# A three-layer graph attention network: exponentials behind the last gelu of a step, sums of scores one chunk sooner, VectorE's work in another order

## The chip, the cores and the metric

The kernel runs on one core of a Trainium2 chip. Five engines of that core work side by side: TensorE (PE) multiplies matrices, VectorE (DVE) and ScalarE (ACT) work on elements, GpSimd (POOL) does too, and SyncE (SP) issues transfers. Each runs its own list of instructions in order and waits for the others on semaphores. The metric is the device time of one execution in microseconds (us), here the median of three runs.

## What is computed

64 graphs of 128 nodes with 256 features pass through three layers. The reference, cut to what matters:

```python
h = maximum(layernorm(x), 0)                     # per node, over 256 features
for l in range(3):
    si, sj = h @ attn_w[l, :d], h @ attn_w[l, d:]
    scores = leaky(si[:, :, None] + sj[:, None, :] + attn_b[l])   # slope 0.2
    attn = softmax(where(adj + eye > 0, scores, -inf))
    agg = attn @ h
    r = layernorm(h + agg) * g1 + beta1
    ff = gelu(r @ W1[l] + b1[l]) @ W2[l] + b2[l]                  # 256 -> 1024 -> 256
    h = layernorm(r + ff) * g2 + beta2
out = x + h
```

The large products are made from high and low parts: each operand is split into hi (rounded) and lo (the rest), and hi*hi + hi*lo + lo*hi is summed.

## The kernel before

The work is cut into **steps**. A step takes one group of four graphs (512 node columns) through one layer; there are 16 groups and 3 layers, so 48 steps. Within a step the hidden 1024 features are eight **chunks** c = 0 to 7. On TensorE chunk c is W1 (6 matmuls of 512 columns into a PSUM buffer U with two slots), and two chunks later W2 (12 matmuls of 256 columns into F). Between them ScalarE runs gelu twice on U, once into G and once, rounded, into Ghi; the low part Glo = G - Ghi is a subtraction by VectorE (chunks 1 to 6) or GpSimd (chunks 0 and 7, `POOL_CHUNKS`). gelu c waits for Glo c-2, since G has two slots; W1 of chunk c waits for gelu c-2, since U has two; W2 of chunk c waits for Glo c.

Around the chunks of group n in a step, each engine does work of other groups, in an order written out by hand in its `body`: of `nxt` (n+1) the first layernorm and its transposes, of `far` (n+2) the exponentials and the aggregate, of `last` (n+3) the scores, of `prev` (n-1) the second layernorm, and in layer 0 the input of a new group (n+4). Functions that the change moves:

- On ScalarE: `exps` (four exponentials of the scores `t` with `negm` as bias; their sums go to `den`), `features` (the input's relu), `store_sj` and `load_sj` (a row of scores goes to DRAM and comes back spread over all partitions into `t`), `add_si` (sums of scores: `t` + si). `copy_eT` copies the transposed exponentials; `affine_h` makes hT and Hhi. Gelu and the exponential need different activation tables, so a table load stands at each change between them.
- On VectorE: `reciprocal` of `den`, `residual` (r = T * rden + xs), `statistics1` and `aggregate1`, `dots` (si and sj of a later group), `residual2`, `statistics2`, `aggregate2`, `centre2` and `finish2` (second layernorm), `h_rows` (two instructions on 1024 columns), `copy_s`, `mask_leaky_max` (mask added, leaky step, maxima `negm`), and for a new group `statistics0`, `aggregate0`, `mask`, `minus_mean`.
- On GpSimd: `rstd` (variance to 1/sqrt), `split_h` (Hlo, two halves), and in layer 2 `output` (adds the input to the result).

There is one `t`, one `e`, one `den`, one `r`, one `rs0`. Each layer's steps run in a hardware loop, two steps a turn, with some steps written out at its head and tail: in layer 0 eight steps are looped, in layers 1 and 2 twelve. In the body of before, VectorE's order is this:

```python
split_g by chunk; c == 0: reciprocal, residual, statistics1, dots, aggregate1, dots, residual2, statistics2
c == 2: aggregate2, centre2, statistics0    c == 3: aggregate0, mask, finish2
c == 4: minus_mean, h_rows, copy_s          c == 7: mask_leaky_max
```

## Time and profile before

| | |
|---|---|
| median of 3 runs | 1387.15 us (1383.18 to 1387.34) |
| the profiled execution | 1387.07 us, its span 1385.3 us |
| PE busy | 1257.4 us, 91% of the span |
| DVE busy | 1240.7 us, 90% |
| ACT busy | 1060.9 us, 77% |
| POOL busy | 533.8 us, 39% |
| mean granted TensorE clock | 0.989 |

Two engines are busy for nine tenths of the span. Matmuls are pipelined, so a busy PE can still lose time between its matmuls; what a stretch costs is read from where an instruction starts and the next one starts. An instruction that is held back inside its engine counts as busy too, so a duration is to be compared with the shortest one of its kind.

### The profile page before, as it was taken

The numbers are of one execution on the slowest core, as the hardware profiler recorded it, in microseconds if no ns is written. First come the engines' busy times: TensorE is split into PE (matmuls) and PEld (weight loads), VectorE is DVE, ScalarE is ACT, GpSimd is POOL, SyncE is SP. The second block draws the span as 40 slices with busy tenths as digits, with TensorE's granted clock in tenths as the row PEclk, the third lists the DMA queues.
The fourth block names the chain that finished last, engine by engine and source line by source line (L and its number), as shares of the span: only waits on it lengthen the run. The fifth ranks groups of instructions, "written<-read, shape, count | busy, mean of one in ns | idle before, by whom it ended". The sixth has DMA issues, their size and how long they took to land.

```text
span 1385.3 us, 26720 instructions
## 1 busy us (share of the span) xinstructions
PE 1257.4 (91%) x7880; PEld 1115.3 (81%) x7880; DVE 1240.7 (90%) x2963; ACT 1060.9 (77%) x1950; POOL 533.8 (39%) x541
## 2 busy tenths in 40 slices
PE   1499998999999999999999999999999999999997
PEld 1388887888888888888888888888888887888896
DVE  5789989999899899988988998999999999999985
ACT  3678788788787888778777878788787878777863
POOL 3334333343343333333333333333443544454452
PEclk9999999999999999999999999999999999999999
DMA  6111110111210003000000000000111121112112
GB/s 183 53 32 40 54 32 30 30 38 43 67 43 8 17 9 111 17 8 8 8 15 8 8 8 15 9 9 17 39 39 38 45 68 38 42 43 67 38 32 77
DMA packets 58475, 51.32 MB, mean 37 GB/s; under 512 B 13616, under 2 KB 51376, under 8 KB 58416
## 3 DMA queue, kind: packets, MB, share of 16 engines
q1 hardware_dynamic: 44880, 38.17, 9.1%
q10 hardware_dynamic: 13536, 12.42, 3.1%
q8 instruction: 30, 0.49, 0.1%
q14 instruction: 29, 0.24, 0.1%
HBM read 42.09 MB, written 8.48 MB: 37 GB/s over the span
## 4 chain that ended last, share of the span: by engine, by line
PE 37%; DVE 30%; ACT 15%; issue 13%; DVEq 2%; DMA 1%; ACTq 1%; POOL 0%
PE F L926 17%; PE U L901 16%; DVE t L618 5%; DVE junk L575 5%; ACT t L433 4%; DVE st L643 4%; DVE st L682 3%; DVE t L614 3%; DVE F L676 3%; PE T L885 3%; DVE r L636 2%; ACT G L491 2%; ACT Ghi L493 2%; DVE Glo L654 2%; ACT eT L450 1%
## 5 line engine op out<-in xcount | busy, mean ns | idle before, releaser
L926 PE MATMUL F<-W2hi,Ghi 128*128 128x256 f32 x1536 | 448.6, 292 | 49.1 <-DVE Glo L654 44.9
L491 ACT ACTIVATE G<-U,b1c 128x512 f32<-128x512 f32 x384 | 265.1, 690 | 252.5 <-PE U L901 214.0
L926 PE MATMUL F<-W2lo,Ghi 128*128 128x256 f32 x1536 | 430.7, 280 | 0.0
L926 PE MATMUL F<-W2hi,Glo 128*128 128x256 f32 x1536 | 430.4, 280 | 0.0
L926 PEld LDWEIGHTS F<-W2hi,Ghi 128*128 128x128 f32 x1536 | 291.6, 190 | 80.0 <-DVE Glo L654 51.7
L926 PEld LDWEIGHTS F<-W2lo,Ghi 128*128 128x128 f32 x1536 | 291.9, 190 | 11.8
L926 PEld LDWEIGHTS F<-W2hi,Glo 128*128 128x128 f32 x1536 | 291.7, 190 | 0.0
L901 PE MATMUL U<-Hhi,W1hi 128*128 128x512 f32 x768 | 250.5, 408 | 28.9 <-ACT Ghi L493 28.9
L654 DVE TENSOR_TENSOR Glo<-G,Ghi 128x512 fp32r<-128x512 f32 x288 | 244.2, 862 | 26.7 <-ACT Ghi L493 23.7
L493 ACT ACTIVATE Ghi<-U,b1c 128x512 fp32r<-128x512 f32 x384 | 264.6, 689 | 0.0
L362 POOL TENSOR_TENSOR Glo<-G,Ghi 128x512 fp32r<-128x512 f32 x96 | 127.7, 1330 | 305.1 <-ACT Ghi L493 305.1
L901 PE MATMUL U<-Hlo,W1hi 128*128 128x512 f32 x768 | 241.8, 397 | 0.0
L901 PE MATMUL U<-Hhi,W1lo 128*128 128x512 f32 x768 | 241.7, 396 | 0.0
L357 POOL TENSOR_TENSOR Hlo<-hT,Hhi 128x512 fp32r<-128x512 f32 x96 | 177.9, 1869 | 163.5 <-ACT Hhi L466 158.0
L901 PEld LDWEIGHTS U<-Hlo,W1hi 128*128 128x128 f32 x768 | 146.0, 190 | 33.1
L901 PEld LDWEIGHTS U<-Hhi,W1lo 128*128 128x128 f32 x768 | 145.8, 190 | 32.7
L575 DVE SCALAR_TENSOR_TENSOR junk<-xs,rows 128x256 bf16<-128x256 f32 x384 | 143.4, 428 | 18.2 <-DVE st L643 11.8
L901 PEld LDWEIGHTS U<-Hhi,W1hi 128*128 128x128 f32 x768 | 118.1, 191 | 38.1 <-ACT Ghi L493 32.5
L324 POOL TENSOR_TENSOR ve<-mv,epsc 128x4 f32<-128x4 f32 x63 | 18.1, 287 | 242.8 <-DVE mv L687 196.6
L420 ACT ACTIVATE e<-t,negm 128x128 f32<-128x128 f32 x192 | 98.5, 515 | 11.1 <-DVE negm L621 10.5
L456 ACT ACTIVATE r<-r,nmr,rs 128x256 f32<-128x256 f32 x192 | 99.6, 606 | 6.0 <-POOL nmr L337 6.0
L876 PE MATMUL T<-xs,eT 128*128 (+1 forms) x384 | 95.4, 393 | 1.7 <-ACT eT L450 1.5
(67 smaller groups left out, 1845.0 us busy)
## 6 DMA issues: line engine op xcount, KB each, us to landing
xin<-in_x_dram SPq DMA_DIRECT2D x32, 512.0 KB, 3.8
t<-sj_dram ACTq DMA_DIRECT2D x46, 256.0 KB, 3.1
out_dram<-xs SPq DMA_DIRECT2D x15, 512.0 KB, 4.6
adjin<-in_adj_dram SPq DMA_DIRECT2D x16, 256.0 KB, 3.8
W1raw<-in_L_gnn_W_dram SPq DMA_DIRECT2D x3, 1024.0 KB, 7.4
W2raw<-in_L_gnn_W_dram SPq DMA_DIRECT2D x3, 1024.0 KB, 9.7
rows<-in_L_gnn_attn_w_dram SPq DMA_DIRECT2D x3, 256.0 KB, 5.1
rows<-in_L_gnn_g_dram SPq DMA_DIRECT2D x6, 128.0 KB, 4.7
```

What stands on the lines that cost most here:

```text
L357: nc.gpsimd.tensor_tensor(Hlo[p][:, k, :], hT[:, k, :], Hhi[p][:, k, :].bitcast(F32), ALU.subtract).then_inc(h_lo, 1)
L362: nc.gpsimd.tensor_tensor(Glo[c % 4][:, :], G[:, c % 2, :], Ghi[c % 4][:, :].bitcast(F32), ALU.subtract).then_inc(glo_pool, 1)
L420: nc.scalar.activation(e[:, q, :], t[:, :, q], ACT.Exp, bias=negm[:, q:q + 1], accum_out=den[:, q:q + 1]).then_inc(exp_done, 1)
L456: nc.scalar.activation(r[:, q, :], r[:, q, :], ACT.Identity, bias=nmr1[:, q:q + 1], scale=rs1[:, q:q + 1]).then_inc(n1_done, 1)
L491: nc.scalar.activation(G[:, c % 2, :], U[:, c % 2, :], ACT.Gelu, bias=b1c[:, l, c:c + 1]).then_inc(gelu_done, 1)
L493: nc.scalar.activation(Ghi[c % 4][:, :], U[:, c % 2, :], ACT.Gelu, bias=b1c[:, l, c:c + 1]).then_inc(gelu_done, 1)
L575: nc.vector.scalar_tensor_tensor(out=junk[:, k % 2, :], in0=xs[:, g, q, :], scalar=1.0, in1=row(l, a), op0=ALU.mult, op1=ALU.mult, accum_o ...
L618: nc.vector.scalar_tensor_tensor(out=t[:, :, :], in0=t[:, :, :], scalar=SLOPE, in1=t[:, :, :], op0=ALU.mult, op1=ALU.max).then_inc(max_ste ...
L654: nc.vector.tensor_tensor(Glo[c % 4][:, :], G[:, c % 2, :], Ghi[c % 4][:, :].bitcast(F32), ALU.subtract).then_inc(glo_ready, 1)
L876: last = nc.tensor.matmul(T[:, q // PER, (q % PER) * D:(q % PER + 1) * D], eT[:, q, :], xs[:, g, q, :], start=True, stop=True, skip_group_ ...
L901: last = nc.tensor.matmul(U[:, c % 2, :], w[:, k, cols], h[:, k, :], start=(at_ == 0), stop=(at_ == len(pairs) - 1))
L926: last = nc.tensor.matmul(F[:, p, b, d0:d0 + D], g[:, toks], w[:, c, :], start=(c == 0 and q % PER == 0 and at_ == 0), stop=(c == KH - 1 a ...
```

## The change

ScalarE: `exps` of a group moves from behind gelu 0 of one step to behind gelu 7 of the step before (but for the first group, which has none before it); `features` moves from chunk 5 to chunk 3; `load_sj` stands in front of `affine_h`, no longer behind it; `add_si` moves from chunk 6 to chunk 5. VectorE: `mask_leaky_max` is cut into `mask_scores` (chunk 5) and `leaky_max` (chunk 6); `reciprocal` moves to chunk 4 of the step before; `residual2` goes to chunk 1, `statistics2` to 2, `aggregate2` and `h_rows` to 3, `centre2` and `finish2` to 4; the new group's pieces move up by a chunk, but for `mask`, which goes from 3 to 4. GpSimd: the two `rstd` change places. No instruction is added or removed in the loops. The diff, without its repeated prologue calls:

```diff
@@ -383,10 +383,10 @@
                 split_g(at(l, i, 0), 0)
                 if nxt is not None:
                     rstd1(nxt)
+                if input_group(l, i, 4) is not None:
+                    rstd(input_group(l, i, 4), mv0, in_mv, ve0, rs0, in_rs)
                 if prev is not None:
                     rstd(prev, mv2, mv2_done, ve2, rs2, rs2_steps)
-                if input_group(l, i, 4) is not None:
-                    rstd(input_group(l, i, 4), mv0, in_mv, ve0, rs0, in_rs)
                 if nxt is not None:
                     split_h(nxt, 1 - p)
                 if prev is not None and layer(l, i, -1) == L - 1:
@@ -515,7 +515,7 @@
                 n, nxt, far, last = at(l, i, 0), at(l, i, 1), at(l, i, 2), at(l, i, 3)
                 for c in range(KH):
                     gelu(n, l, c)
-                    if c == 0 and far is not None:
+                    if c == 0 and l == 0 and isinstance(i, int) and i == 0:
                         exps(far)
                     if c == 1:
                         if last_of_layer(l, i):
@@ -524,16 +524,19 @@
                             w2_hi_part(l, 4, 5)
                     if c == 2 and nxt is not None:
                         normalise1(nxt)
-                    if c == 3 and last is not None:
-                        store_sj(last, group(l, i, 3))
+                    if c == 3:
+                        if last is not None:
+                            store_sj(last, group(l, i, 3))
+                        if input_group(l, i, 4) is not None:
+                            features(input_group(l, i, 4))
                     if c == 4:
+                        if last is not None:
+                            load_sj(last)
                         if nxt is not None:
                             affine_h(nxt, layer(l, i, 1), 1 - p)
+                    if c == 5:
                         if last is not None:
-                            load_sj(last)
-                    if c == 5:
-                        if input_group(l, i, 4) is not None:
-                            features(input_group(l, i, 4))
+                            add_si(last, 1 - p)
                         if last_of_layer(l, i):
                             w1_hi_part(l + 1, 2, 5)
                         if first_of_layer(l, i):
@@ -541,13 +544,14 @@
                     if c == 6:
                         if far is not None:
                             copy_eT(far)
-                        if last is not None:
-                            add_si(last, 1 - p)
                         if last_of_layer(l, i):
                             w1_hi_part(l + 1, 5, 7)
-                    if c == KH - 1 and last_of_layer(l, i):
-                        w1_hi_part(l + 1, 7, KH)
-                        w2_hi_part(l + 1, 0, 4)
+                    if c == KH - 1:
+                        if last is not None:
+                            exps(last)
+                        if last_of_layer(l, i):
+                            w1_hi_part(l + 1, 7, KH)
+                            w2_hi_part(l + 1, 0, 4)
 
             steps(act, body)
             for q in range(1, GPI, 2):
@@ -606,7 +610,7 @@
                 after(dve, t_ready, GPI * (n - 1))
                 nc.vector.tensor_scalar(ssc[:, p, :], sij[:, g, 0:GPI], ab[:, l:l + 1], None, ALU.add).then_inc(s_copied, 1)
 
-            def mask_leaky_max(n, g, l):
+            def mask_scores(n, g, l):
 
                 if l == 0:
                     dve.wait_ge(mask_done, n + 1)
@@ -614,6 +618,9 @@
                 nc.vector.scalar_tensor_tensor(out=t[:, :, :], in0=masked[:, g, :, :].rearrange("p q j -> p j q"),
                                                scalar=-BIG, in1=t[:, :, :], op0=ALU.mult,
                                                op1=ALU.add).then_inc(max_steps, 1)
+
+            def leaky_max(n):
+
                 dve.wait_ge(max_steps, 3 * n + 1)
                 nc.vector.scalar_tensor_tensor(out=t[:, :, :], in0=t[:, :, :], scalar=SLOPE, in1=t[:, :, :],
                                                op0=ALU.mult, op1=ALU.max).then_inc(max_steps, 1)
@@ -750,21 +759,23 @@
             minus_mean(3)
             dve.wait_ge(cb_ready, 2)
             h_rows(0, 0, 0)
-            mask_leaky_max(2, 2, 0)
+            mask_scores(2, 2, 0)
+            leaky_max(2)
 
             def body(l, i, p):
                 n, nxt, far, last, prev = at(l, i, 0), at(l, i, 1), at(l, i, 2), at(l, i, 3), at(l, i, -1)
                 new = input_group(l, i, 4)
                 for c in range(KH):
-                    if c == 2 and prev is not None:
+                    if c == 3 and prev is not None:
                         dve.wait_ge(bn2, GPI * (prev + 1))
-                    if c == 3 and new is not None:
+                    if c == 2 and new is not None:
                         dve.wait_ge(in_bn, GPI * (new + 1))
                     if c not in POOL_CHUNKS:
                         split_g(n, c)
                     if c == 0:
+                        if l == 0 and isinstance(i, int) and i == 0:
+                            reciprocal(nxt)
                         if nxt is not None:
-                            reciprocal(nxt)
                             residual(nxt, group(l, i, 1))
                             statistics1(nxt)
                             dve.wait_ge(bn1, GPI * (nxt + 1))
@@ -778,44 +789,53 @@
                             dots(last, group(l, i, 3), layer(l, i, 3), range(1, GPI))
                         if first_of_layer(l, i):
                             w2_lo(l, 0, 4)
+                    if c == 1:
+                        if new is not None:
+                            statistics0(new)
                         if prev is not None:
                             residual2(prev, 1 - p)
+                    if c == 2:
+                        if new is not None:
+                            aggregate0(new)
+                        if prev is not None:
                             statistics2(prev, 1 - p)
-                    if c == 2:
-                        if prev is not None:
-                            aggregate2(prev)
-                            centre2(prev, group(l, i, -1), 1 - p, layer(l, i, -1))
-                        if new is not None:
-                            statistics0(new)
                         if last_of_layer(l, i):
                             w1_lo(l + 1, 0, 2)
                         if first_of_layer(l, i):
                             w2_lo(l, 4, 5)
-                    if c == 3:
-                        if new is not None:
-                            aggregate0(new)
-                            mask(new)
-                        if prev is not None:
-                            finish2(prev, group(l, i, -1), layer(l, i, -1))
-                    if c == 4:
                         if new is not None:
                             minus_mean(new)
+                    if c == 3:
+                        if prev is not None:
+                            aggregate2(prev)
                         if l == 1 and isinstance(i, int) and i == ITEMS - 1:
                             dve.wait_ge(cb_ready, L)
                         if nxt is not None:
                             h_rows(nxt, 1 - p, layer(l, i, 1))
                         if last is not None:
                             copy_s(last, group(l, i, 3), 1 - p, layer(l, i, 3))
+                    if c == 4:
+                        if far is not None:
+                            reciprocal(far)
+                        if prev is not None:
+                            centre2(prev, group(l, i, -1), 1 - p, layer(l, i, -1))
+                        if new is not None:
+                            mask(new)
+                        if prev is not None:
+                            finish2(prev, group(l, i, -1), layer(l, i, -1))
                     if c == 5:
                         if last_of_layer(l, i):
                             w1_lo(l + 1, 2, 5)
                         if first_of_layer(l, i):
                             w2_lo(l, 5, KH)
-                    if c == KH - 1:
+                        if last is not None:
+                            mask_scores(last, group(l, i, 3), layer(l, i, 3))
+                    if c == 6:
+                        if last is not None:
+                            leaky_max(last)
                         if l == 1 and isinstance(i, int) and i == ITEMS - 2:
                             add_rows(2)
-                        if last is not None:
-                            mask_leaky_max(last, group(l, i, 3), layer(l, i, 3))
+                    if c == KH - 1:
                         if last_of_layer(l, i):
                             w1_lo(l + 1, 5, 7)
 
```

## Rows read from the trace of the kernel before

**Rows 1.** Busy time in the loops of layers 0, 1 and 2 (us, each engine's busy time, instructions, clock).

```profile
142.60:378.50 235.90, 215.51 (x1314) 189.47 (x1313) 214.09 (x545) 186.06 (x344) 93.33 (x97) 0.96 0.12 36
567.10:867.90 300.80, 283.71 (x1807) 252.58 (x1807) 269.91 (x639) 233.74 (x429) 101.75 (x110) 1.00 0.03 10
1001.10:1302.90 301.80, 283.90 (x1806) 252.72 (x1805) 286.99 (x639) 233.84 (x429) 132.81 (x121) 1.00 0.15 48
```

**Rows 2.** Waits in layer 1's loop: total us, times, longest.

```profile
PEld F L926 <- DVE Glo L654: 15.4, 11, 1.5
```

**Rows 3.** Timeline of PE in one step of layer 1 (start, duration, line, operation).

```profile
621.82 0.63 PE L901 MATMUL U<-Hhi,W1hi 128*128 128x512 f32 x2
...
628.73 0.28 PE L926 MATMUL F<-W2hi,Ghi 128*128 128x256 f32 x1
...
630.85 0.73 PE L901 MATMUL U<-Hhi,W1hi 128*128 128x512 f32 x2 [0.57 <-ACT Ghi L493]
...
633.38 0.39 PE L926 MATMUL F<-W2hi,Ghi 128*128 128x256 f32 x1 [0.87 <-DVE Glo L654]
```

**Rows 4.** The chain that ended last, one piece of it: start, us, what.

```profile
663.88 1.40 PE F L926 x12
```

**Rows 5.** Timeline of ACT in the same step of layer 1.

```profile
617.30 1.77 ACT L433 ACTIVATE t<-t,ssc 128x128 f32<-128x128 f32 x4
...
623.50 0.69 ACT L491 ACTIVATE G<-U,b1c 128x512 f32<-128x512 f32 x1 [3.27 <-PE U L901]
...
624.78 1.28 ACT L420 ACT_TABLE_LOAD   x1
...
629.53 0.69 ACT L491 ACTIVATE G<-U,b1c 128x512 f32<-128x512 f32 x1
...
638.35 0.78 ACT L466 ACTIVATE hT<-T,be1c,g1c 128x512 f32<-128x512 f32 x1 [0.51 <-PE T L885]
...
641.01 0.70 ACT L491 ACTIVATE G<-U,b1c 128x512 f32<-128x512 f32 x1
```

**Rows 6.** Timeline of DVE in the same step of layer 1.

```profile
619.22 1.06 DVE L614 SCALAR_TENSOR_TENSOR t<-masked,t 128x512 f32<-128x512 f32 x1 [1.54 <-ACT t L433]
...
623.75 1.66 DVE L636 SCALAR_TENSOR_TENSOR r<-T,rden,xs 128x256 f32<-128x256 f32 x4 [0.43 <-DVE rden L626]
...
630.05 1.23 DVE L676 TENSOR_TENSOR F<-F,hres 128x1024 f32<-128x1024 f32 x1
...
632.66 1.27 DVE L654 TENSOR_TENSOR Glo<-G,Ghi 128x512 fp32r<-128x512 f32 x2
```

**Rows 7.** Groups by line and form in layer 1's loop: busy us, mean ns, idle before.

```profile
L654 DVE TENSOR_TENSOR Glo<-G,Ghi 128x512 fp32r<-128x512 f32 x66 | 52.1, 803 | 3.9 <-ACT Ghi L493 3.3
...
L618 DVE SCALAR_TENSOR_TENSOR t<-t 128x512 f32<-128x512 f32 x12 | 21.8, 1820 | 0.4
...
L607 DVE TENSOR_SCALAR ssc<-sij,ab 128x4 f32 x11 | 13.9, 1259 | 0.0
```

**Rows 8.** Timeline of DVE in layer 0, a `copy_s` with GpSimd idle.

```profile
226.14 0.22 DVE L607 TENSOR_SCALAR ssc<-sij,ab 128x4 f32 x1
```

**Rows 9.** Timeline of DVE in an unrolled step of layer 1.

```profile
919.10 0.69 DVE L618 SCALAR_TENSOR_TENSOR t<-t 128x512 f32<-128x512 f32 x1
...
924.05 1.25 DVE L575 SCALAR_TENSOR_TENSOR junk<-xs,rows 128x256 bf16<-128x256 f32 x1
```

**Rows 10.** Timeline of POOL in the same step of layer 1.

```profile
624.84 1.29 POOL L362 TENSOR_TENSOR Glo<-G,Ghi 128x512 fp32r<-128x512 f32 x1 [3.25 <-ACT Ghi L493]
...
639.87 3.57 POOL L357 TENSOR_TENSOR Hlo<-hT,Hhi 128x512 fp32r<-128x512 f32 x2 [4.29 <-ACT Hhi L466]
```

**Rows 11.** Timeline of DVE in layer 2's loop.

```profile
1051.16 2.54 DVE L654 TENSOR_TENSOR Glo<-G,Ghi 128x512 fp32r<-128x512 f32 x1 [0.27 <-ACT Ghi L493]
```

**Rows 12.** Timeline of POOL in layer 2's loop.

```profile
1050.30 2.85 POOL L379 TENSOR_TENSOR xs<-xs,xin 128x1024 f32 x1
```

**Rows 13.** DMA issues on the page: KB each, us from issue to landing.

```profile
t<-sj_dram ACTq DMA_DIRECT2D x46, 256.0 KB, 3.1
```

More of the change, by code:

```diff
@@ L729, in _ @@
             mask(1)
-            mask_leaky_max(0, 0, 0)
+            mask_scores(0, 0, 0)
+            leaky_max(0)
             minus_mean(1)
@@ L741, in _ @@
             minus_mean(2)
-            mask_leaky_max(1, 1, 0)
+            mask_scores(1, 1, 0)
+            leaky_max(1)
             dots(2, 2, 0)
```

## Prediction

> **What bounds the kernel now.** I read the busy time by stretch first, then the waits of one stretch, then one step engine by engine. A step (one group of four graphs through one layer) has 164 matmuls, so the three looped stretches of [rows 1] hold 8, 11 and 11 steps: 29.49 us a step in layer 0, 27.35 in layer 1, 27.44 in layer 2. All three are over what TensorE needs. One chunk of W2 takes 1.40 us [rows 4]. In [rows 3] the chunk that starts at 628.73 is followed at 630.85 by the next (2.12) and that one at 633.38 (2.53), so 0.72 + 1.13 = 1.85 us are lost there; 27.35 - 1.85 = 25.5 is **TensorE's floor** for a step. The cause stands in [rows 2]: 15.4 us in 11 steps waiting for a low part Glo of VectorE. In [rows 5] ScalarE runs gelu 0 at 623.50, then a table load at 624.78, four exponentials and another load, and gelu 1 starts only at 629.53: 4.75 us between the two gelus. VectorE meanwhile does residual, statistics and dots from 623.75, residual2 and statistics2 from 630.05, all in one piece, and Glo 1 starts at 632.66 [rows 6]. So the third W1 chunk after the step's start waits for gelu 1, and W2's chunk 1 for Glo 1. Near the step's end VectorE waits for the sums of scores, 1.54 us ahead of the mask at 619.22 [rows 6].
>
> VectorE is the second limit. It is busy 269.91 / 11 = 24.54 us a step in layer 1, 286.99 / 11 = 26.09 in layer 2, 214.09 / 8 = 26.76 in layer 0 [rows 1]. Part of it is not work: it is **held by GpSimd**. The leaky step takes 1.82 us [rows 7] where 0.69 is its clean time [rows 9]; copy_s 1.26 [rows 7] against 0.22 [rows 8]; the six Glo average 0.803 [rows 7], clean 0.68 (two in 1.27, overlapping, [rows 6]). That is 1.13 + 1.04 + 0.74 = 2.9, so VectorE's clean work is about 21.65 us a step, with some 0.4 of short waits 22.05.
>
> **The change part by part.** *Exponentials behind gelu 7.* The same four exponentials and two loads, 4.75 us, now stand between gelu 7 and the next gelu 0. Lay the step from the first matmul of W1 (621.82, [rows 3]) as zero, without TensorE's stalls. The affine passes start at 638.35 - 621.82 - 1.85 = 14.7 and take 2.66 (638.35 to 641.01, [rows 5]): gelu 5 from 17.3 to 18.5. The sums of scores, now right behind it, take 1.68 (617.30, [rows 5]) to 20.1; gelu 6 and copy_eT to 21.8; gelu 7 waits for its U: the W1 chunk 7 starts some 20.7 in, and gelu starts 1.68 after its chunk (621.82 to 623.50), so 22.4 to 23.7. Then 4.75: gelu 0 at 28.45, which is 3.0 in the next step instead of 1.68, and done at 4.3. TensorE needs that for W1's chunk 2, four chunks in, at 5.5. So in layer 1 the move costs TensorE nothing, with 1.2 us of cover; beyond that each us that ScalarE is late is a us of the step. The new wait is here: the exponentials wait for VectorE's maxima with gelu 0 queued behind them, and TensorE behind gelu 0.
>
> *Sums one chunk sooner.* They need sj back from DRAM. The load takes 3.1 us [rows 13]; issued about when gelu 4 starts (12.8 in) it lands near 16, and the sums begin at 18.5: hidden, 2.5 us of cover. The store that it waits for keeps its place. The sums now delay gelu 6 by 1.7 and with it copy_eT, done at 21.8, while the aggregate starts at 22.1: 0.3 of cover.
>
> *VectorE's spreading.* Nothing is added or removed but the order. Glo 1 no longer stands behind residual2 and statistics2, 2.6 us (630.05 to 632.66, [rows 6]). By the schedule finish2 ends at 20.2. Glo 5, mask, Glo 6, leaky step and maxima follow: the two Glo take 1.3, the rest 619.22 to 623.15 (the reciprocal and the wait behind it, 0.6, lie ahead of 623.75) less the 1.13 for which the leaky step is held, 2.8 [rows 6]. The maxima are done at 24.4, ahead of the exponentials' start at 25.0. The step's first piece, residual, statistics and dots, takes 6.3 (623.75 to 630.05) and so ends 5.5 in the next step, or 6.9 where it is held (below). Glo 1 follows, needed at 9.7. residual2, statistics2, h_rows, centre2 and finish2 fit between the later Glos, each over 2 us ahead of the W2 chunk that needs it. So the 1.85 us of stalls go in layer 1.
>
> *New collisions with GpSimd.* What is held changes place. (a) Glo 0 on GpSimd (1.29 us, [rows 10]) now falls on the dots, as it does in the unrolled step of [rows 9], where a dot took 1.25 instead of 0.42. I charge its whole 1.29. (b) GpSimd's Hlo halves fell on copy_s and Glo 5 (3.57 us for the two at 639.87, [rows 10]); now on Glo 4, centre2 and finish2. No row shows finish2 beside Hlo. Bounds: 0 (they fall on centre2, which reads PSUM and one SBUF operand) to 2 x 1.29 = 2.6. I take 0.9, one of the halves on finish2 and partly over, since by the schedule Hlo starts at 16.0 and 17.3 and centre2 lies from 16.1 to 17.7. (c) Glo 7 on GpSimd fell on the leaky step (1.13). It starts when gelu 7 is done, 23.8; in layer 1 the leaky step now lies from 22.6 to 23.3 and only the maxima, with one operand, beside it: 0. Where VectorE is late it stays, 1.29. (d) In layer 2 GpSimd adds the input to the output, 2.85 us [rows 12], and held Glo 6 for 2.54 [rows 11]. It waits for finish2, which moves from chunk 3 to chunk 4, and so always lands on Glo 5, mask and Glo 6: 2.4 to 2.85.
>
> For (b) the rows show only that a dot and a Glo, both with two SBUF operands, are held. By the Trainium skill (SBUF - State Buffer, Who interferes with whom) any VectorE instruction with two SBUF inputs contends with a GpSimd one that reads SBUF, and one waits for the whole of the other; finish2 has two. By that rule the upper bound of 2.6 holds wherever both halves meet such work, and layer 1 would stand near 26; no row shows this for finish2.
>
> *Sum by layer.* Layer 1: 22.05 + 1.29 + 0.9 = 24.2, under the floor, so the step is **25.5**: 11 x (27.35 - 25.5) = -20 us. Layer 2: 24.2 + 1.29 (Glo 7) + 2.4 = **27.9**, VectorE bound: 11 x (27.9 - 27.44) = +5; from 26.6 to 29 by the bounds. Layer 0: the new group's work is 26.76 - 24.54 = 2.2 more, and minus_mean now waits for GpSimd's rstd behind statistics2, some 0.4: 22.05 + 2.2 + 0.4 + 3 x 1.29 = **28.5**: 8 x (28.5 - 29.49) = -8. There features stands ahead of gelu 4 and waits for minus_mean, so gelu 4 to 6 come 2 to 3 us later; VectorE, later still, hides that. The granted clock of 0.96 in this stretch [rows 1] (the slower of the levels 1.2 and 2.4 GHz for a short part of it, after stalls) I leave: TensorE waits for VectorE there. Of the steps outside these stretches, five have neither a new group nor weights to split; I give each 0.7, -4; the rest, head and tail, 0. GpSimd's swap of rstd is in the order in which its inputs now come and costs nothing. SyncE's loads of the next group wait for features and mask; the mask moves one chunk later and the statistics that need the load one sooner, which leaves them over half a step. Together -20 + 5 - 8 - 4 = -27. The profiled execution is 1387.07, its span 1385.3; the median of the runs, 1387.15, is the same within 0.1. 1387 - 27 = **1360 us**.
>
> **The rivals.** *Most collisions miss* (faster still). If Glo 7 falls on the maxima or on residual in layers 0 and 2 also, these are at 27.2 and 26.6: 8 x 2.3 + 11 x 0.84 + 20 + 4 = 52, so **1335**. For it: VectorE alternates, and 0.7 us earlier is enough. Against: layer 2's output addition puts GpSimd and VectorE just into step.
> *The exponentials hold ScalarE* (slower). The mechanism: both Hlo halves meet two-operand work and Glo 7 the leaky step in every layer, VectorE's maxima come late, the exponentials hold gelu 0, and TensorE stalls at W1's chunk 2. VectorE's step is then 22.05 + 1.29 + 2.6 + 1.29 = 27.2 in layer 1, 29.6 in layer 2, 22.05 + 2.6 + 5.2 = 29.9 in layer 0: -2 + 24 + 3 = +25, **1412**. It decides from the point at which VectorE's load passes 27.4. For it: in the kernel before nearly 5 us a step are held in layer 2 (26.09 - 21.65 = 4.4). Against: in layer 1 copy_s and the leaky step leave GpSimd's way.
> *The gain is given back* (no change). Layer 1 wins its 20, but layer 2 loses 12 (28.5 a step) and layer 0 some 8 (30.5) because gelu 4 behind features is late: **1387**.
>
> **How the numbers follow.** Forecast 0.52, most collisions miss 0.22, given back 0.11, slower 0.15. The forecast's own range, with layer 2 at 27.4 to 28.4 and layer 0 at 27.9 to 29.1, is 1350 to 1371. The range for 8 in 10 takes in the faster rival with its bounds and part of the way to no change: 1325 to 1386. A difference of 0.3%, 4 us, is about what a measurement tells from none. Faster 0.74, same 0.11, slower 0.15.
>
> **What would show it.** Right: in layer 1's loop steps of 25.4 to 25.7, no TensorE wait for Glo, exponentials right behind gelu 7 without a wait for the maxima, a dot held over 1 us in each step; in layer 2 gelu 0 or the exponentials waiting for VectorE and steps near 27.9; in layer 0 steps near 28.5. Wrong: a wait of TensorE for copy_eT or for gelu 0 in layer 1, finish2 never held, or layer 2 below 27.

## The result, and the profile after

The changed kernel takes **1316.96 us** (median of 4 runs, 1316.62 to 1318.26) where the kernel before takes 1386.8 (1383.18 to 1387.34): a ratio of **0.950, 95% interval 0.9486 to 0.9521**. The forecast was 1360 with a range of 1325 to 1386; the gain is 70 us, not 27. The profiled execution took 1316.7 us, its span 1314.7.

Busy time in the loops of layers 0, 1 and 2, each from the first W1 matmul of a step to the first one 8, 11 and 11 steps later; columns as in [rows 1]:

```profile
137.70:345.80 208.10, 204.17 (x1315) 183.29 (x1314) 204.34 (x545) 185.30 (x346) 95.97 (x96) 1.00 0.15 45
526.20:804.10 277.90, 277.90 (x1807) 252.98 (x1806) 246.96 (x639) 235.44 (x430) 117.55 (x110) 1.00 0.04 11
933.70:1230.30 296.60, 282.50 (x1806) 252.79 (x1806) 286.21 (x639) 235.44 (x429) 155.56 (x122) 1.00 0.16 48
```

A step takes 26.01, 25.26 and 26.97 us, before 29.49, 27.35 and 27.44. In layer 1 TensorE is busy for all of 277.90: it has reached its floor. In layers 0 and 2 it is not, and VectorE is busy for 25.54 and 26.02 us of the step. The 70.6 us by which the span is shorter, split at the same steps of the two traces:

| stretch | forecast | measured |
|---|---|---|
| loop of layer 0, 8 steps | -8 | -27.8 |
| loop of layer 1, 11 steps | -20 | -22.9 |
| loop of layer 2, 11 steps | +5 | -5.2 |
| the other steps, head and tail | -4 | -14.7 |

**Layer 1.** In the step that starts at 627.3, ScalarE first, then VectorE, then GpSimd (start, duration, line, operation). L491 is gelu, L420 the exponentials; on VectorE L661 is Glo, L611 `copy_s`, L708 `finish2`, L625 the leaky step; on GpSimd L326 is `rstd`'s power, L357 Hlo, L362 Glo 7:

```profile
630.42 0.69 ACT L491 ACTIVATE G<-U,b1c 128x512 f32<-128x512 f32 x1
...
650.94 1.28 ACT L420 ACT_TABLE_LOAD   x1
652.24 0.52 ACT L420 ACTIVATE e<-t,negm 128x128 f32<-128x128 f32 x1
```

```profile
633.00 0.91 DVE L661 TENSOR_TENSOR Glo<-G,Ghi 128x512 fp32r<-128x512 f32 x1 [0.80 <-ACT Ghi L493]
...
642.05 0.22 DVE L611 TENSOR_SCALAR ssc<-sij,ab 128x4 f32 x1
...
644.42 2.72 DVE L708 SCALAR_TENSOR_TENSOR xs<-xs,rs,rows 128x256 f32 x4
...
649.29 0.68 DVE L625 SCALAR_TENSOR_TENSOR t<-t 128x512 f32<-128x512 f32 x1
650.01 1.09 DVE L628 TENSOR_REDUCE negm<-t 128x4 f32<-128x512 f32 x1
```

```profile
641.01 1.99 POOL L326 TENSOR_TENSOR rs<-ve,mhalf 128x4 f32<-128x4 f32 x1
643.26 2.80 POOL L357 TENSOR_TENSOR Hlo<-hT,Hhi 128x512 fp32r<-128x512 f32 x2 [0.26 <-ACT Hhi L466]
651.00 1.29 POOL L362 TENSOR_TENSOR Glo<-G,Ghi 128x512 fp32r<-128x512 f32 x1 [4.94 <-ACT Ghi L493]
```

`finish2` in the kernel before, for comparison:

```profile
636.37 1.67 DVE L701 SCALAR_TENSOR_TENSOR xs<-xs,rs,rows 128x256 f32 x4
```

This answers [rows 2], [rows 5] and [rows 6]. Gelu 0 comes 3.1 us into the step and holds nobody up. The maxima (650.01 to 651.10) are done before the table load ends, so the exponentials start right behind it. VectorE now waits for gelu (0.80 ahead of Glo 1), not TensorE for VectorE: the 15.4 us of [rows 2] have no line any more. What GpSimd holds has moved: `copy_s` and the leaky step are clean, and one half of Hlo falls on `finish2` (2.72 for four, 1.67 clean).

**Layer 0.** The first W1 matmul of a step, then VectorE from 241.04 on and GpSimd (L579 is a dot, L597 `minus_mean`, L362 Glo 0 or Glo 7), and ScalarE's waits for `minus_mean` in the whole loop (total, times, longest):

```profile
241.87 0.40 PE L921 MATMUL U<-Hhi,W1hi 128*128 128x512 f32 x1
```

```profile
246.30 1.51 DVE L579 SCALAR_TENSOR_TENSOR junk<-xs,rows 128x256 bf16<-128x256 f32 x1
...
253.83 0.17 DVE L597 SCALAR_TENSOR_TENSOR nmr<-mv,rs 128x4 f32<-128x4 f32 x1
...
260.53 2.70 DVE L708 SCALAR_TENSOR_TENSOR xs<-xs,rs,rows 128x256 f32 x4
...
265.31 0.68 DVE L625 SCALAR_TENSOR_TENSOR t<-t 128x512 f32<-128x512 f32 x1
```

```profile
246.18 1.34 POOL L362 TENSOR_TENSOR Glo<-G,Ghi 128x512 fp32r<-128x512 f32 x1 [5.04 <-ACT Ghi L493]
...
265.73 1.41 POOL L362 TENSOR_TENSOR Glo<-G,Ghi 128x512 fp32r<-128x512 f32 x1 [3.97 <-ACT Ghi L493]
```

```profile
ACT xs L411 <- DVE nmr L597: 5.9, 8, 0.9
```

Two holds of the forecast are there, a dot (1.51 for 0.42) and one half on `finish2`. The third is not: the leaky step begins 0.42 us ahead of Glo 7 and stays clean. VectorE's only wait in this step is 0.30 us, so it sets the length (the run with extra work below tests this). The time reaches TensorE through `minus_mean`: `features` waits 0.74 us a step for it, gelu 6 and `copy_eT` come after, and TensorE's one wait in this loop is for eT, 0.49 us a step.

**Layer 2.** VectorE, GpSimd and ScalarE in one step (L379 is the output addition), then TensorE's weight loads in the whole loop (waited for: total, times, longest):

```profile
1156.48 1.51 DVE L579 SCALAR_TENSOR_TENSOR junk<-xs,rows 128x256 bf16<-128x256 f32 x1
...
1168.78 2.58 DVE L708 SCALAR_TENSOR_TENSOR xs<-xs,rs,rows 128x256 f32 x4
...
1172.90 2.81 DVE L661 TENSOR_TENSOR Glo<-G,Ghi 128x512 fp32r<-128x512 f32 x1
1175.63 1.78 DVE L625 SCALAR_TENSOR_TENSOR t<-t 128x512 f32<-128x512 f32 x1
```

```profile
1171.65 3.51 POOL L379 TENSOR_TENSOR xs<-xs,xin 128x1024 f32 x1 [1.76 <-DVE xs L708]
1175.12 1.74 POOL L362 TENSOR_TENSOR Glo<-G,Ghi 128x512 fp32r<-128x512 f32 x1
```

```profile
1151.54 0.53 ACT L420 ACTIVATE e<-t,negm 128x128 f32<-128x128 f32 x1 [2.57 <-DVE negm L628]
```

```profile
PEld U L921 <- ACT Ghi L493: 16.3, 11, 1.6
```

The output addition holds Glo 6 (2.81 for 0.68, as in [rows 11, 12]); Glo 7 stands behind it on GpSimd and so still meets the leaky step (1.78, before 1.82 in layer 1 [rows 7]). The maxima come late, the exponentials wait 2.57 us for them with gelu 0 behind, and TensorE waits 1.5 us a step for gelu 0. That is the chain that the rival "the exponentials hold ScalarE" described; here it costs 1.7 us a step over TensorE's floor.

### The profile page after: what moved, and what is told of

It is laid out like the page before. It is cut to its first block, busy times and chain, and to the rows that moved or that the text cites. A ratio compares the mean times of both kernels' runs of the same rounds, so it can differ in the third digit from the quotient of the medians.

```text
span 1314.7 us, 26720 instructions
## 1 busy us (share of the span) xinstructions
PE 1232.6 (94%) x7880; PEld 1108.4 (84%) x7880; DVE 1187.1 (90%) x2963; ACT 1064.8 (81%) x1950; POOL 591.7 (45%) x541
## 4 chain that ended last, share of the span: by engine, by line
PE 42%; issue 23%; POOL 12%; DVE 12%; ACT 7%; DMA 1%; ACTq 1%; DVEq 1%; POOLq 1%; SPq 0%
PE F L946 19%; PE U L921 18%; PE T L896 3%; POOL xs L379 3%; POOL rs L326 2%; POOL Glo L362 2%; POOL Hlo L357 2%; DVE xs L708 2%; POOL rs L335 2%; PE T L905 1%; DVE xs L700 1%; ACT G L491 1%; ACT Ghi L493 1%; DVE hres L672 1%; DVE junk L579 1%
## 5 line engine op out<-in xcount | busy, mean ns | idle before, releaser
L946 PE MATMUL F<-W2hi,Ghi 128*128 128x256 f32 x1536 | 443.7, 289 | 3.8 <-DVE W2lo L721 3.0
L491 ACT ACTIVATE G<-U,b1c 128x512 f32<-128x512 f32 x384 | 265.9, 692 | 132.7 <-PE U L921 129.7
L362 POOL TENSOR_TENSOR Glo<-G,Ghi 128x512 fp32r<-128x512 f32 x96 | 136.2, 1419 | 404.3 <-ACT Ghi L493 404.3
L661 DVE TENSOR_TENSOR Glo<-G,Ghi 128x512 fp32r<-128x512 f32 x288 | 225.4, 783 | 74.1 <-ACT Ghi L493 73.8
L921 PE MATMUL U<-Hhi,W1hi 128*128 128x512 f32 x768 | 245.4, 401 | 20.6 <-ACT Ghi L493 20.4
L579 DVE SCALAR_TENSOR_TENSOR junk<-xs,rows 128x256 bf16<-128x256 f32 x384 | 171.6, 502 | 18.6 <-DVE st L650 11.8
L324 POOL TENSOR_TENSOR ve<-mv,epsc 128x4 f32<-128x4 f32 x63 | 54.6, 866 | 225.8 <-DVE mv L694 181.4
L357 POOL TENSOR_TENSOR Hlo<-hT,Hhi 128x512 fp32r<-128x512 f32 x96 | 132.3, 1387 | 22.4 <-ACT Hhi L466 20.5
L420 ACT ACTIVATE e<-t,negm 128x128 f32<-128x128 f32 x192 | 98.3, 515 | 43.6 <-DVE negm L628 43.3
L708 DVE SCALAR_TENSOR_TENSOR xs<-xs,rs,rows 128x256 f32 (+1 forms) x188 | 126.0, 728 | 0.0
```

What stands on the lines that cost most here:

```text
L324: nc.gpsimd.tensor_tensor(ve[:, :], mv[:, :, 1], epsc[:, :], ALU.add).then_inc(steps_sem, 1)
L357: nc.gpsimd.tensor_tensor(Hlo[p][:, k, :], hT[:, k, :], Hhi[p][:, k, :].bitcast(F32), ALU.subtract).then_inc(h_lo, 1)
L362: nc.gpsimd.tensor_tensor(Glo[c % 4][:, :], G[:, c % 2, :], Ghi[c % 4][:, :].bitcast(F32), ALU.subtract).then_inc(glo_pool, 1)
L420: nc.scalar.activation(e[:, q, :], t[:, :, q], ACT.Exp, bias=negm[:, q:q + 1], accum_out=den[:, q:q + 1]).then_inc(exp_done, 1)
L491: nc.scalar.activation(G[:, c % 2, :], U[:, c % 2, :], ACT.Gelu, bias=b1c[:, l, c:c + 1]).then_inc(gelu_done, 1)
L579: nc.vector.scalar_tensor_tensor(out=junk[:, k % 2, :], in0=xs[:, g, q, :], scalar=1.0, in1=row(l, a), op0=ALU.mult, op1=ALU.mult, accum_o ...
```

## The experiments

Step times are lengths of the three loops over 8, 11 and 11 steps. Ratios are against the kernel before, run on the same chip beside each. Diffs are against the changed kernel, but for `e3_exps_only`, which is against the kernel before.

| kernel | us | ratio, 95% | layer 0 | layer 1 | layer 2 |
|---|---|---|---|---|---|
| before | 1386.8 | 1 | 29.49 | 27.35 | 27.44 |
| changed | 1316.96 | 0.950 (0.9486 to 0.9521) | 26.01 | 25.26 | 26.97 |
| e4_spread_only | 1332.88 | 0.962 (0.9588 to 0.9644) | 26.54 | 26.10 | 26.23 |
| e1_exps_back | 1351.87 | 0.975 (0.9725 to 0.9781) | 28.45 | 26.12 | 26.32 |
| e2_sums_back | 1365.39 | 0.985 (0.9822 to 0.9879) | 27.99 | 26.76 | 26.93 |
| e3_exps_only | 1402.25 | 1.012 (1.0087 to 1.0146) | 29.16 | 27.80 | 27.95 |
| e5_extra_dve | 1334.74 | 0.963 (0.9612 to 0.9652) | 27.00 | 25.26 | 27.44 |
| e6_no_output | 1296.27 | 0.935 (0.9336 to 0.9373) | 26.02 | 25.26 | 25.26 |
| e7_out_moved | 1297.47 | 0.936 (0.9345 to 0.9377) | 26.02 | 25.26 | 25.34 |
| e9_feat_back | 1331.39 | 0.961 (0.9564 to 0.9647) | 27.01 | 25.26 | 26.99 |
| e8_exps_feat_back | 1347.36 | 0.972 (0.9678 to 0.9764) | 27.91 | 26.12 | 26.31 |

**The spreading alone.** VectorE and GpSimd in the new order, ScalarE in the old one:

```diff
# ScalarE
-c == 0 and first step: exps(far)
+c == 0:  exps(far)
-c == 3:  features(new)        c == 4: load_sj(last) ahead of affine_h
-c == 5:  add_si(last)         c == 7: exps(last)
+c == 4:  load_sj(last) behind affine_h
+c == 5:  features(new)        c == 6: add_si(last) behind copy_eT
# VectorE
-c == 4:  reciprocal(far)
+c == 0:  reciprocal(nxt)
```

> VectorE's and GpSimd's order of the changed kernel (with the reciprocal at the step's head), with ScalarE's order of the kernel before: exponentials behind gelu 0, sums in chunk 6, features in chunk 5. Theory (the spreading carries more than half of the gain): Glo 1 no longer late, only the wait for gelu 1 stays: layer 1 near 26.1, layer 0 26.5 to 27, layer 2 near 27: 1335 to 1345 us. Rival (the spreading pays only with the exponentials moved): 1365 us or more.

TensorE's weight loads, then VectorE, in the loop of layer 1:

```profile
PEld U L916 <- ACT Ghi L493: 8.6, 11, 0.8
```

```profile
DVE t L616 <- ACT t L433: 16.2, 11, 1.5
```

The new order of VectorE's work brings 54 of the 70 us (with GpSimd's swap of two `rstd`, which wasn't tried apart), a little more than expected: layer 2 is at 26.23, where 27 was expected. In layer 1 the stall for Glo 1 is gone and the one for gelu 1 is left, 8.6 us in 11 steps. VectorE still waits for the sums of scores (L433), 1.5 us a step.

**The exponentials undone.** Back behind gelu 0, with their reciprocal, and the rest as changed:

```diff
-c == 0 and first step: exps(far)
+c == 0:                exps(far)
-c == 7:                exps(last)
-c == 4:                reciprocal(far)     # VectorE
+c == 0:                reciprocal(nxt)
```

> The changed kernel with one part undone: the exponentials stand behind gelu 0 again, and the reciprocal at the head of the step. Theory (VectorE's spreading carries most, and the exponentials' place only the wait of TensorE for gelu 1): gelu 1 ends some 9.0 us into the step where W1's chunk 3 would start at 8.3, so layer 1's step goes from 25.26 to about 26.0; layers 0 and 2, where VectorE sets the step, stay near 26.0 to 26.5 and 27.0. Sum 1328 to 1335 us. Rival (the exponentials' place carries most): layer 1 is back near 27.3 and the total at 1345 us or more.

The waits of TensorE's weight loads in the loop of layer 1; then of ScalarE and of TensorE in that of layer 0:

```profile
PEld U L916 <- ACT Ghi L493: 8.6, 11, 0.8
```

```profile
ACT xs L411 <- DVE nmr L595: 11.9, 8, 1.5
```

```profile
PE T L891 <- ACT eT L450: 8.5, 8, 1.1
PE T L884 <- ACT Hhi L466: 7.3, 8, 0.9
```

Layer 1 is as in the run before: 0.86 us over the floor, of which TensorE's wait for gelu 1 behind the exponentials is 0.78. Layer 2 is faster without the move (26.32 against 26.97), since there the exponentials need not wait for late maxima. Layer 0 missed the expectation and with it the total (1352, expected 1328 to 1335): it is 2.4 us slower than in the changed kernel, more than the gelu stall. There `features` (L411) waits 1.5 us for `minus_mean`, TensorE waits for Hhi (L884, the transposes of the exponentials) and the aggregate for eT. The last two runs below take this up.

**The sums undone.** `add_si` back behind `copy_eT` at chunk 6:

```diff
-c == 5: add_si(last)
+c == 6: add_si(last) behind copy_eT
```

> The changed kernel with one part undone: the sums of scores stand behind copy_eT in chunk 6 again. Theory (what counts is when VectorE's maxima are done, because the exponentials and behind them gelu 0 wait for them): the mask starts 2 us later, GpSimd's Glo 7 meets Glo 6 or the leaky step, the maxima end near 27 instead of 24.8, gelu 0 some 2 us later, of which TensorE has 1.2 of cover: each step 1 us longer, 1317 + 45 = about 1355 us, with exponentials waiting for the maxima in every layer. Rival (the sums' place is hidden): 1317 within 4 us.

ScalarE, VectorE and TensorE's weight loads in the loop of layer 1:

```profile
ACT e L420 <- DVE negm L628: 24.1, 11, 2.2
```

```profile
DVE t L618 <- ACT t L433: 19.6, 11, 1.8
```

```profile
PEld U L921 <- ACT Ghi L493: 12.8, 11, 1.2
```

Read upwards from the sums: VectorE's mask waits 1.8 us for them, the exponentials 2.2 for the maxima behind the mask, TensorE 1.2 for gelu 0 behind the exponentials. Layer 1 loses 1.5 us a step and layer 0 2.0, so the total is 10 us over the expected one. Layer 2 loses nothing, against the expectation: VectorE waits 1.8 us a step for the sums there too, but the output addition falls into that wait. Glo 6 takes 1.74 instead of 2.81 and the leaky step 0.68 instead of 1.78, and these 2.2 us pay for the wait.

**The exponentials alone,** in the kernel before, with VectorE's old order:

```diff
-c == 0: exps(far)
+c == 0 and first step: exps(far)     c == 7: exps(last)
-c == 0: reciprocal(nxt)              # VectorE
+c == 4: reciprocal(far)              # and once ahead of the first step
```

> The kernel before with one part of the change alone: the exponentials behind gelu 7, the reciprocal in chunk 4; VectorE's order, the sums and features as before. Theory (the move needs the earlier maxima and the spreading): the exponentials wait for maxima that end 1.3 us into the next step, gelu 0 ends 6.1 in, TensorE stalls 0.6 at W1's chunk 2 and still over 1 at Glo 1: layer 1 stays at 27.2 to 27.5, the total at 1380 to 1395 us. Rival (the move is the main gain by itself): 1350 us or less.

ScalarE and TensorE's weight loads in the loop of layer 1:

```profile
ACT e L420 <- DVE negm L624: 19.2, 11, 1.7
```

```profile
PEld F L932 <- DVE Glo L657: 18.6, 11, 1.9
PEld U L907 <- ACT Ghi L493: 8.1, 11, 0.8
```

This move by itself makes the kernel 1.2% slower, more than was expected: the maxima come last on VectorE, so the exponentials wait for them and TensorE for gelu 0 (8.1 us), and its wait for Glo 1 grows from 15.4 [rows 2] to 18.6. It pays only on top of the other two parts: with the spreading but late sums (`e2_sums_back`) the kernel is 32 us slower than with the spreading alone, though there `features` and `load_sj` have also moved.

**VectorE loaded with 1.0 us more** behind `finish2`, to see where VectorE sets the time and whether Glo 7 then meets the leaky step:

```diff
 finish2(prev, ...)
+for q in range(3): bn_stats(stx[:, q, :], rows[:, l % 2, 0, :])   # stx: a new tile that nobody reads
```

> The changed kernel with about 1.0 us of work added to VectorE in each step behind finish2: three statistics over 256 columns into a tile that nobody reads. It tells where VectorE is the bound. Theory: layer 0's step of 26.0 is VectorE's own, without a gap, and the leaky step now starts 0.4 us ahead of GpSimd's Glo 7; a later VectorE loses that too: layer 0 at 27.0 to 28.2; layer 2 at 28.0; layer 1 has about 2.8 us of idle time there and the maxima end 1 us ahead of the exponentials, so 25.3 to 25.5. Total 1340 to 1353 us. Rival (layer 0 is bound by ScalarE's chain to copy_eT, for which TensorE's aggregate waits 0.65 us): layer 0 at most 26.4, total under 1335 us.

ScalarE, VectorE and GpSimd at the end of a step of layer 0 (L492 is gelu 7, L626 the leaky step, L363 Glo 7):

```profile
269.92 0.69 ACT L492 ACTIVATE G<-U,b1c 128x512 f32<-128x512 f32 x1 [0.39 <-DVE Glo L662]
```

```profile
270.75 0.69 DVE L662 TENSOR_TENSOR Glo<-G,Ghi 128x512 fp32r<-128x512 f32 x1
271.35 0.70 DVE L626 SCALAR_TENSOR_TENSOR t<-t 128x512 f32<-128x512 f32 x1
```

```profile
271.27 1.94 POOL L363 TENSOR_TENSOR Glo<-G,Ghi 128x512 fp32r<-128x512 f32 x1 [4.43 <-ACT Ghi L494]
```

Layer 0 takes the whole 0.99, layer 1 nothing (TensorE's floor covers it), layer 2 only 0.47: VectorE's hold there changes with its position, as the output addition then meets Glo 5 (2.3 us) instead of Glo 6 (2.8). So VectorE sets the time in layers 0 and 2. In layer 0 the wait of `features` for `minus_mean` grows from 0.74 to 1.28 us a step and TensorE's for eT from 0.49 to 1.04. The total, 1334.74, is under the expected 1340 to 1353 by layer 2, where 28.0 was expected. In layer 0 the leaky step is still clean, although VectorE is 1 us later: gelu 7 waits for Glo 5, so Glo 7 moves along with VectorE and comes 0.1 us ahead of the leaky step. That it is clean is luck. In layer 2 of the same run gelu 7 waits for Glo 5 too, Glo 7 comes 0.15 us ahead, and the leaky step is held (VectorE's Glo 5 and leaky step, GpSimd's Glo 7):

```profile
1185.53 2.31 DVE L662 TENSOR_TENSOR Glo<-G,Ghi 128x512 fp32r<-128x512 f32 x1
...
1189.37 1.79 DVE L626 SCALAR_TENSOR_TENSOR t<-t 128x512 f32<-128x512 f32 x1
```

```profile
1189.22 1.38 POOL L363 TENSOR_TENSOR Glo<-G,Ghi 128x512 fp32r<-128x512 f32 x1 [1.94 <-ACT Ghi L494]
```

**The output addition.** First cut to one column, then moved by one step, behind the first `rstd` of the next step:

```diff
# e6_no_output
-xs[:, g, :, :] = xs[:, g, :, :] + xin
+xs[:, g, :, 0:1] = xs[:, g, :, 0:1] + xin[:, :, 0:1]
# e7_out_moved, GpSimd's body
 rstd1(nxt)
+if older is not None and layer of older == 2: output(older, ...)   # older: group n-2
 ...
-if prev is not None and layer of prev == 2: output(prev, ...)
+if this is the last step:                   output(prev, ...)
```

> The changed kernel with GpSimd's output addition in layer 2 cut to one column in 256, so the input is left out of the result but for that column. Theory (layer 2's 27.0 is the hold of Glo 6 by that addition, 2.1 us, and behind it the leaky step by Glo 7, 1.1): layer 2 at 25.3 to 25.6, without exponentials waiting for the maxima: 1317 - 11 x 1.5 = about 1300 us. Rival (the later finish2 and Hlo hold layer 2 up): 26.5 or more, 1311 us or more.

> The changed kernel with GpSimd's output addition one step later, behind rstd1, where GpSimd has 4 us free and VectorE does residual2 and statistics2, which have one operand in SBUF at most beside PSUM, and waits 0.4 us; layer 2 has three steps written out ahead of its loop for it. Theory (it is where the addition falls, not that it is there): layer 2 at 25.3 to 25.8, 1299 to 1306 us. Rival (the 2.4 us only hold another piece of VectorE): layer 2 at 26.5 to 27, 1312 to 1318 us.

Layer 2's loop after the move (columns as in the first fence), and the addition on GpSimd in two of its steps:

```profile
935.40:1214.20 278.80, 278.45 (x1806) 252.58 (x1805) 268.07 (x637) 235.73 (x430) 140.64 (x121) 1.00 0.17 52
```

```profile
1121.32 2.92 POOL L379 TENSOR_TENSOR xs<-xs,xin 128x1024 f32 x1
...
1146.61 2.40 POOL L379 TENSOR_TENSOR xs<-xs,xin 128x1024 f32 x1
```

Without the addition layer 2 stands at the floor of 25.26, so all of its 1.7 us over the floor comes from that one instruction. Moved, it runs at the step's start, where VectorE has slack and the maxima are far; it then holds Glo 2 in some steps, which costs little: 25.34. **1297.47 us (4 runs, 1296.60 to 1298.79) beats both kernels**, and is 0.985 of the changed one.

**Where `features` stands.** Back to chunk 5, behind the sums; once in the changed kernel, once with the exponentials also undone:

```diff
-c == 3: features(new)
+c == 5: features(new) behind add_si      # e9_feat_back; e8_exps_feat_back: and the edit of e1_exps_back
```

> The changed kernel with features alone back in chunk 5, behind the sums. Theory (gelu 6 and copy_eT come after features, some 1.3 us later than now, the aggregate waits longer and Glo 6 and the maxima are 0.5 to 1 us later, on VectorE's chain that sets layer 0): layer 0 at 26.5 to 27.2, the other layers as they are, total 1321 to 1331 us. Rival (features' place is hidden in either chunk): layer 0 at 26.0, total 1317 within 4 us.

> The kernel with the exponentials behind gelu 0 again, and also features back in chunk 5 (behind the sums). It asks why layer 0's step was 28.45 us with only the exponentials put back. Theory (ScalarE's chain in front of copy_eT: gelu 1 late makes Glo 1, the new group's statistics and minus_mean late, features waits 1.5 for it in front of gelu 4, and the sums stand in front of gelu 6 and copy_eT, so TensorE's aggregate waits): without the wait in chunk 3, but with features and sums both ahead of gelu 6, the aggregate still waits some 1.5 us: layer 0 at 27.2 to 27.8, total 1340 to 1346 us. Rival (features' wait for minus_mean is all of it): layer 0 at 26.5 as with ScalarE's old order throughout, total 1329 to 1334 us.

TensorE's waits for eT in the loop of layer 0, in the changed kernel, in `e9_feat_back` and in `e8_exps_feat_back`; then its only wait there in `e4_spread_only`, which is for gelu:

```profile
PE T L896 <- ACT eT L450: 3.9, 8, 0.7
```

```profile
PE T L896 <- ACT eT L450: 12.4, 8, 1.6
```

```profile
PE T L891 <- ACT eT L450: 12.3, 8, 1.6
```

```profile
PE U L916 <- ACT Ghi L493: 5.9, 8, 0.8
```

With `features` in front of gelu 6 the step of layer 0 is 1.0 us longer, and the wait for eT, which `copy_eT` makes behind gelu 6, grows from 0.5 to 1.55 us: that accounts for it. But putting it back doesn't mend `e1_exps_back` (28.45 to 27.91): the wait for `minus_mean` goes, and with it TensorE's for Hhi (0.9 a step), but that for eT grows by 0.5. The reason that I gave for layer 0 of that kernel covers 0.5 of the 2.4 us. The run with ScalarE wholly in the old order has the exponentials at gelu 0 too and is at 26.54; it differs from `e8_exps_feat_back` only in the sums and `load_sj`. So beside exponentials at gelu 0 the early sums (with `load_sj`) are what costs layer 0 there, 1.4 us. They do it by way of `copy_eT`: the wait for eT, 1.54 us a step, doesn't exist in `e4_spread_only`, and the one for gelu is not shorter there. Both totals, 1331.39 and 1347.36, lie just above what was expected.

## Why the prediction was wrong

- **TensorE's floor, right.** 25.5 forecast, 25.26 measured in layer 1 of the changed kernel and of four others; 0.24 x 11 = 2.6 us of the miss.
- **The two stalls of layer 1, right, by cause and size.** 0.72 for gelu 1 and 1.13 for Glo 1 were forecast; undoing the exponentials brings 0.86 back, and the spreading takes 27.35 to 26.10, 1.25. The exponentials start without a wait, and `finish2` is held by one half, 1.05 (forecast 0.9). One detail failed: in layer 1 no dot is held in nine of the eleven steps, as gelu 0 is so late that Glo 0 starts when the last dot does (GpSimd waits instead, and Glo 1 is held by 0.23); in the other two the last dot takes 1.55.
- **The sums' cover, right in layer 1, wrong in layer 0.** The 0.3 us of cover between eT and the aggregate is gone in layer 0, where `features` delays ScalarE: TensorE waits 0.5 there. The forecast had VectorE hide that; it is rather the place where VectorE's lateness reaches TensorE, by `minus_mean` and `features`. With the 1.55 of `e9_feat_back` ScalarE's order sets the step.
- **VectorE's clean work, mis-sized.** This is the first failed term: 21.65 us a step, found by subtracting holds from busy time. In layer 1 VectorE is now busy 246.96 / 11 = 22.45, of which 1.05 (`finish2`) and on average some 0.2 each (Glo 1, and the dot of two steps) are held: about 21.0 is clean. The hold that I had not subtracted stands in the groups by line and form of layer 1's loop, here `h_rows`' second instruction, in the kernel before and then in the changed one:

```profile
L667 DVE TENSOR_TENSOR hres<-hres,rows 128x1024 f32<-128x1024 f32 x11 | 16.9, 1535 | 0.4
```

```profile
L674 DVE TENSOR_TENSOR hres<-hres,rows 128x1024 f32<-128x1024 f32 x11 | 13.5, 1225 | 0.4
```

  That is 0.31 of the 0.65; no single line shows the rest. In layer 0 two more charges were too many: 0.4 for `minus_mean`'s wait, which came right behind `statistics2` (253.83; it moved up by two chunks, from 4 to 2, not by one), and 0.4 of short waits, of which 0.30 is left. So 21.0 + 2.2 + 0.3 = 23.5 where 24.65 stood, and the step without holds measures 23.6.
- **"Where VectorE is late it stays, 1.29", false in layer 0.** This is the second failed term. Glo 7 starts where the schedule had it, 23.86 us into the step (265.73 - 241.87; forecast 23.8, layer 1 23.7). It is VectorE that isn't late enough: its leaky step starts at 23.44, 1.4 later than in layer 1 but still 0.42 ahead of Glo 7, with less work ahead of it than was charged. Nor does more work on VectorE simply bring the collision, as I took it to: gelu 7 then waits for Glo 5 and takes Glo 7 along, and 0.1 us decides who is held. Holds in layer 0 are 1.09 (dot) + 1.03 (`finish2`) + 0.26 (`mask`) = 2.4, forecast 3.87. Together 26.0 instead of 28.5, 20 us of the 43 missed.
- **Layer 2, mechanism right, size not.** VectorE-bound, exponentials holding gelu 0, addition on Glo 6, Glo 7 on the leaky step: all as forecast. Holds measure 2.13 + 1.09 + 1.09 + 0.96 = 5.27 (forecast 5.88) and the rest 21.7 (22.05): 26.97 where 27.9 stood. Against 27.44 before, a loss of 0.46 a step became a gain of 0.47: 10 us.
- **Steps outside the loops, put at nothing without a reason.** Three unrolled steps of layer 0 with a new group fell from 27.8 to 28.0 us to 25.3 to 25.6 (first W1 matmul to the next one), 7 us, where I gave nothing. They and the others make 11 us.
- **The rivals.** "Most collisions miss" had the right direction and 1335. Its loops would be 27.2 and 26.6, with one hold less in each; measured are 26.0 and 27.0, so the hold went in layer 0 only, and the rest of the gain is clean work. "The exponentials hold ScalarE" comes nearest in `e3_exps_only`, 1402 where 1412 was worked out for the whole change: without the spreading and the early sums the exponentials wait for the maxima and TensorE for gelu 0, 0.74 us a step in layer 1. But TensorE's larger wait there, 1.69 for Glo 1, isn't part of that rival.
- **Two slips in the working,** on which the forecast doesn't hang. VectorE's first piece would end 24.4 + 6.3 - 25.5 = 5.2 into the next step, not 5.5. And the bounds given under (b) and (d) put layer 2 between 27.0 and 30.1, not 26.6 and 29.

By the prediction's own signs of being right, layer 1 had no TensorE wait for Glo and exponentials right behind gelu 7, and in layer 2 the exponentials waited for VectorE; but the steps (25.26, 26.97 and 26.0) and a dot held in each step of layer 1 failed. Of its signs of being wrong one came: layer 2 below 27, if only by 0.03.

## What to carry over

Where two engines have the same floor within a few per cent, size the second engine's work from its clean instructions, each at its shortest duration; what is left after subtracting the holds that one happens to see carries every hold that one missed, and the error counts in each step. Before a collision is charged to a moved instruction, follow the other side too: if what starts it waits for the moved engine, the two move together, and their fixed distance decides, which can be 0.1 us. And an order is one thing: exponentials behind the last gelu cost 1.2% alone and gain 2.6% on top of the other parts (1351.87 to 1316.96; but against the spreading alone, 1332.88, all of ScalarE's moves together gain 1.2%), and the next bound was a single GpSimd instruction that could be put elsewhere for 1.5% more.

## What was not expected of the hardware

GpSimd can be the one that waits. In layer 0 of the run with extra work Glo 7 is due at 271.27 while VectorE's Glo 6 runs; VectorE's leaky step follows at 271.35 without a gap and is clean (0.70), and Glo 7 takes 1.94 instead of 1.29. In layer 1 of the changed kernel `rstd`'s power takes 1.99 beside `h_rows`; in layer 0 the same instruction for the new group, beside statistics with one operand, takes 1.01 (at 252.79). The Trainium skill (SBUF - State Buffer, Who interferes with whom) says that the engine that issues first has the shared port for its whole instruction, and that outside its two-port modes a VectorE instruction contends with GpSimd's reads only if it has two SBUF inputs. The traces agree: `centre2`, which reads PSUM and one SBUF operand, lasts 1.63 us for four beside the first half of Hlo, and `finish2` with two SBUF operands grows by 1.05 beside the rest of it. That with back-to-back VectorE instructions GpSimd can wait through two of them, no row had shown before. It doesn't always: due 0.08 to 0.13 us ahead of the leaky step it waited in all 8 steps of layer 0, due 0.12 to 0.15 ahead it went first in all 11 of layer 2 of the same run.

The granted clock in the loop of layer 0 rose from 0.96 [rows 1] to 1.00, the upper of its two levels (2.4 GHz) throughout. TensorE's stalls there are shorter than before; which of them had lowered it wasn't tried.
